# Four-network kernel on 8 cores: the last network's first product in float32r over stacked high and low parts, evicted in groups of four and three tiles

### What is the reference?

```python
x = x + conv_ref(_gn(x), ...)                 # masked 3x3 convolution, 32 hidden channels, relu, 1x1
v = _gn(x)
h = _gconv1x1(cat(v, grid), fc0_w, fc0_b)     # 4 groups of 10 channels, 256 x 256 pixels
for i in range(4):
    h = _spectral_conv(h, w1[i], w2[i]) + _gconv1x1(h, w_w[i], w_b[i])
    if i < 3:
        h = _gswish(h, betas[i])
h = _gswish(_gconv1x1(h, fc1_w, fc1_b), betas[3])   # 10 -> 128 channels per group: "fc1"
x = x + _gconv1x1(h, fc2_w, fc2_b)                  # 128 -> 2 channels per group: "fc2"
```

### What was edited?

- fc1 runs in float32r. Activations are split into a high part (rounded) and a low part (the rest), and the weights too. A "stack" for one unit and block holds, in each strip's 32 partitions, high, low, high and the two constant rows; the weights hold the matching parts, so that one product of 32 rows sums all three terms.
- Stacks are made while the last network runs: VectorE splits a unit (two operations), shuffles the high parts of a block into place (two operations of two strips), four DMAs bring the low parts, and VectorE rounds the stack in place. There are 32 stacks per image; shuffles and DMAs run three stacks ahead, rounding one.
- fc1 tiles go round a ring of seven PSUM banks, and are evicted in groups of four and three tiles in turn. fc2 sums all 12 positions of a unit in the eighth bank; VectorE adds it to the result once per unit (11 times per image, before 64).
- The weights of blocks are no longer stored and loaded again for each image. `unit(u)` is contiguous in `hmem` now. In the last spectral layer, ScalarE evicts three banks of each unit (before two) and VectorE one (before two), and VectorE makes the first stacks between its copies.

```diff
-    for k in range(NBLK):
-        inside[:, 8 + k] = (row < NBLK * WID) & (row % NBLK == k) | (row == NBLK * WID)
+    inside[:, 8] = (row // WID == 2) | (row == 31)
+    inside[:, 9] = 1.0 - 2.0 * inside[:, 8]
...
-        f2w = sb("f2w", [128, NBLK, G, 32])
+        f1w = sb("f1w", [128, G, FF], F32R); f2w = sb("f2w", [128, NBLK, G, 32])
...
+        GROUPS = [(7 * (q // 2) + 4 * (q % 2), 3 + (q + 1) % 2) for q in range(2 * TILES // 7 + 1)]
+        GROUPS = [(t, min(n, TILES - t)) for t, n in GROUPS if t < TILES]
+        NG = len(GROUPS)
+        STACKS = FFP // G
+        SLOTS = 4
...
-        def fc_bank(p, r):
-            return 4 * (p % 2) + r if r else 4 * (p % 4 in (1, 2))
-        def sum_bank(m):
-            return 7 if m == BATCHES else fc_bank(2 * m, 0)
-        def act(p):
-            if p % 4 == 2 and p >= 4 * BLOCKS:
-                return unit(2)
-            whole = (acts[:, 0:2048], acts[:, 2048:4096], belows[:, 0:2048], spare)[p % 4]
-            return whole.rearrange("p (s z) -> p s z", s=4)
-        def added(u):
-            return BATCHES if u == PU else u * (BLOCKS // 2)
-        def unit(u):
-            return hmem[:, :].rearrange("p (s z) -> p s z", s=4)[:, :, u * ROW2:u * ROW2 + ROW2]
+        SUM_BANK = 7
+        def group_with(tile):
+            return 2 * (tile // 7) + (tile % 7 >= 4)
+        def act_of_group(q):
+            return (acts[:, 0:2048], acts[:, 2048:4096], single[:, :], spare)[q % 4].rearrange("p (s z) -> p s z", s=4)
+        def act_of_tile(tile):
+            q = group_with(tile)
+            return act_of_group(q)[:, tile - GROUPS[q][0], :]
+        def unit(u, mem=hmem):
+            return mem[:, 2048 * u:2048 * u + 2048].rearrange("p (s z) -> p s z", s=4)
+        def high(u):
+            if u >= 3:
+                return unit(u % 2)
+            return xt[:, 2048 * (u % 2):2048 * (u % 2) + 2048].rearrange("p (s z) -> p s z", s=4)
+        def stack(n, h=hmem, w=work):
+            if n < 12 or n in (14, 15):
+                at = (0, 2048, 6144, 4096)[n % SLOTS]
+                return w[:, at:at + 2048].rearrange("p (s z) -> p s z", s=4)
+            return unit(2 + n % SLOTS, h)
...
+                def lows(n):
+                    u, k = divmod(n, NBLK)
+                    sp_.wait_ge(s_shuffled, i * STACKS + (n + 1))
+                    for c in range(4):
+                        sp_.dma_start(stack(n)[32 * c + WID:32 * c + 2 * WID], unit(u)[32 * c + k:32 * c + 3 * WID:NBLK]
+                                      ).then_inc(s_stack[n % SLOTS], 16)
+                for n in range(3):
+                    lows(n)
...
+                        if NBLK * u + k + 3 < STACKS:
+                            lows(NBLK * u + k + 3)
...
-                def fc1(p):
-                    n, g = divmod(p, G)
-                    u, k = divmod(n, NBLK)
-                    for r in range(4):
-                        mm = nc.tensor.matmul(PS[:, fc_bank(p, r), :], block_w[32 * r:32 * r + 32, k, g, :],
-                                              unit(u)[32 * r:32 * r + 32, g, :],
+                def fc1(q):
+                    first, count = GROUPS[q]
+                    for tile in range(first, first + count):
+                        n, g, r = tile // (4 * G), tile // 4 % G, tile % 4
+                        if tile % (4 * G) == 0:
+                            pe.wait_ge(s_round, i * STACKS + (n + 1))
+                        mm = nc.tensor.matmul(PS[:, tile % 7, :], f1w[32 * r:32 * r + 32, g, :],
+                                              stack(n, hmem_r, work_r)[32 * r:32 * r + 32, g, :],
                                               start=True, stop=True, tile_position=(32 * r, 0))
-                        if r in (0, 3):
-                            mm.then_inc(s_fc1, 1)
-                def fc2(p, bank, first):
+                    mm.then_inc(s_fc1, 1)
+                def fc2(p):
                     u, kg = divmod(p, BLOCKS)
                     k, g = divmod(kg, G)
+                    if kg == 0:
+                        pe.wait_ge(s_fo, i * PU + (u + HEAD_FO))
                     for c in range(4):
-                        mm = nc.tensor.matmul(PS[32 * c:32 * c + 32, bank, :], f2w[:, k, g, :],
-                                              act(p)[:, c, :],
-                                              start=first, stop=not first, tile_position=(0, 32 * c))
-                    return mm
+                        mm = nc.tensor.matmul(PS[32 * c:32 * c + 32, SUM_BANK, :], f2w[:, k, g, :], act_of_tile(4 * p + c),
+                                              start=kg == 0, stop=kg == BLOCKS - 1 or p == FFP - 1, tile_position=(0, 32 * c),
+                                              skip_group_check=True)
+                    if p % 2:
+                        mm.then_inc(s_fc2, 1)
                 pe.wait_ge(s_fcw, 1)
-                pe.wait_ge(s_blockw, (i + 1) * 16)
+                pe.wait_ge(s_fcsplit, 1)
                 pe.wait_ge(s_hrow, (i + 1) * (4 * PU) - 1)
                 pe.wait_ge(s_hlast, (i + 1) * PU - 1)
-                for m in range(BATCHES + 1):
-                    if m < BATCHES:
-                        if m:
-                            pe.wait_ge(s_silu, i * (2 * FFP) + (4 * m - 1))
-                        fc1(2 * m)
-                        if m > 1:
-                            pe.wait_ge(s_fo, i * BATCHES + (m - 1 + HEAD_FO))
-                        if m:
-                            pe.wait_ge(s_silu, i * (2 * FFP) + 4 * m)
-                        else:
-                            pe.wait_ge(s_hrow, (i + 1) * (4 * PU))
-                            pe.wait_ge(s_hlast, (i + 1) * PU)
-                        fc1(2 * m + 1)
-                    if m:
-                        pe.wait_ge(s_silu, i * (2 * FFP) + (4 * m + (m < BATCHES)))
-                        fc2(2 * m - 2, sum_bank(m), True)
-                        fc2(2 * m - 1, sum_bank(m), False).then_inc(s_fc2, 1)
+                fc1(0)
+                pe.wait_ge(s_hrow, (i + 1) * (4 * PU))
+                pe.wait_ge(s_hlast, (i + 1) * PU)
+                fc1(1)
+                for q in range(NG):
+                    pe.wait_ge(s_silu, i * NG + (q + 1))
+                    if q + 2 < NG:
+                        fc1(q + 2)
+                    first, count = GROUPS[q]
+                    for p in range(first // 4, (first + count) // 4):
+                        fc2(p)
...
-                            nc.scalar.activation(unit(u)[:, 0:2], PS[:, at:at + 2, :], ACT.Identity).then_inc(s_hrow, 1)
-                for s in range(2 * FFP):
-                    p, rest = divmod(s, 2)
-                    act_.wait_ge(s_fc1, i * (2 * FFP) + (s + 1))
-                    strips, bank = (slice(1, 4), fc_bank(p, 1)) if rest else (slice(0, 1), fc_bank(p, 0))
-                    nc.scalar.activation(act(p)[:, strips, :], PS[:, bank:bank + (3 if rest else 1), :],
+                            nc.scalar.activation(unit(u)[:, 0:3], PS[:, at:at + 3, :], ACT.Identity).then_inc(s_hrow, 1)
+                for q in range(NG):
+                    act_.wait_ge(s_fc1, i * NG + (q + 1))
+                    first, count = GROUPS[q]
+                    nc.scalar.activation(act_of_group(q)[:, 0:count, :], PS[:, first % 7:first % 7 + count, :],
                                          ACT.Silu).then_inc(s_silu, 1)
...
+            def split(i, u, strips=slice(0, 4)):
+                V.tensor_copy(high(u)[:, strips, :].bitcast(F32R), unit(u)[:, strips, :])
+                V.drain()
+                V.tensor_tensor(unit(u)[:, strips, :], unit(u)[:, strips, :], high(u)[:, strips, :], ALU.subtract)
+                V.drain()
+            def shuffle(i, n, half=None):
+                u, k = divmod(n, NBLK)
+                for part in (0, 1) if half is None else (half,):
+                    strips = slice(2 * part, 2 * part + 2)
+                    V.stream_shuffle(stack(n)[:, strips, :], high(u)[:, strips, :], [NBLK * (q % WID) + k for q in range(3 * WID)] + [30, 31])
+                if half != 0:
+                    V.drain().then_inc(s_shuffled, 1)
+            def rounded(i, n):
+                dve.wait_ge(s_stack[n % SLOTS], 64 * (i * (STACKS // SLOTS) + (n // SLOTS + 1)))
+                V.tensor_copy(stack(n, hmem_r, work_r), stack(n)).then_inc(s_round, 1)
...
-                    V.tensor_copy(unit(u)[:, 2:4], PS[:, at + 2:at + 4, :]).then_inc(s_hlast, 1)
+                    V.tensor_copy(unit(u)[:, 3:4], PS[:, at + 3:at + 4, :]).then_inc(s_hlast, 1)
+                    if 1 <= u <= 4:
+                        dve.wait_ge(s_hrow, i * (4 * PU) + (3 * PU + 1))
+                        V.drain()
+                        split(i, 0, slice(u - 1, u))
+                    elif 5 <= u <= 8:
+                        shuffle(i, *divmod(u - 5, 2))
+                    elif u == 9:
+                        rounded(i, 0)
+                    elif u == 10:
```

(92 more changed lines are left out.)

### What does the profiler show before the change?

The page is one execution under the profiler, slowest core; times in us unless marked ns, Lnnn a source line. Parts: engine busy times, 40 slices in busy tenths (PEclk is TensorE's granted clock), DMA queues, the critical chain, the costliest instruction groups (busy, mean ns, idle before and its releaser), DMA issues.

```text
span 2028.5 us, 66131 instructions; the slowest of 8 cores (2021.9 to 2028.5 us)
## 1 busy us (share of the span) xinstructions
PE 1947.9 (96%) x30788; PEld 778.7 (38%) x30788; DVE 924.6 (46%) x1265; ACT 1341.0 (66%) x1317; POOL 48.1 (2%) x55
## 2 busy tenths in 40 slices
PE   4799999999999999999999999999999999999998
PEld 1355542222245553222224556222223555522222
DVE  6777741222357773122156776222226677511111
ACT  1144449999824347999964443999993444499997
POOL 6100000000000000000000000000000000000000
PEclk9799999999999999999999999999999999999999
DMA  8211121221041011132123111013204111101000
GB/s 213 76 43 28 27 49 35 57 54 28 20 113 32 17 35 30 45 68 39 18 52 85 27 28 50 20 45 71 23 15 100 39 27 27 49 1 19 9 17 11
DMA packets 64267, 88.42 MB, mean 44 GB/s; under 512 B 10896, under 2 KB 60016, under 8 KB 61808
## 3 DMA queue, kind: packets, MB, share of 16 engines
q1 hardware_dynamic: 59817, 78.20, 16.7%
q10 hardware_dynamic: 4175, 5.98, 1.0%
HBM read 66.51 MB, written 17.63 MB: 41 GB/s over the span
## 4 chain that ended last, share of the span: by engine, by line
PE 90%; DVE 3%; ACT 3%; DVEq 1%; issue 1%; ACTq 0%; POOL 0%
PE PS L770 26%; PE PS L781 23%; PE PS L707 9%; PE PS L715 8%; PE PS L660 7%; PE PS L593 5%; PE PS L533 4%; PE PS L622 2%; PE PS L543 1%; ACT hmem L854 1%; PE PS L678 1%; PE PS L638 1%; PE PS L643 1%; ACT work L861 1%; DVEq L1152 0%
## 5 line engine op out<-in xcount | busy, mean ns | idle before, releaser
L861 ACT ACTIVATE work<-PS 128x512 f32<-128x512 f32 x608 | 575.4, 1028 | 43.1 <-PE PS L770 43.1
L770 PE MATMUL PS<-hmem,single 32*128 32x512 f32 x4096 | 567.1, 637 | 6.7 <-ACT work L861 4.4
L770 PEld LDWEIGHTS PS<-hmem,single 32*128 32x128 f32 x4096 | 167.3, 183 | 406.5 <-ACT work L861 114.9
L781 PE MATMUL PS<-work,f2w 128*32 128x512 f32 x2432 | 297.4, 599 | 0.0
L854 ACT ACTIVATE hmem<-PS 128x2048 f32<-128x2048 f32 x132 | 248.0, 1879 | 60.0 <-PE PS L715 44.0
L835 ACT ACTIVATE gst<-PS 128x264 f32<-128x264 f32 x80 | 29.6, 424 | 376.1 <-PE PS L638 191.1
L1227 DVE SCALAR_TENSOR_TENSOR work<-PS,work 128x512 f32<-128x512 f32 x132 | 91.3, 692 | 396.8 <-PE PS L781 396.8
L1140 DVE STREAM_TRANSPOSE work<-hmem 128x2048 f32<-128x2048 f32 x108 | 238.3, 2274 | 46.4 <-ACT hmem L854 46.4
L861 ACT ACTIVATE gst<-PS 128x512 f32<-128x512 f32 (+1 forms) x256 | 249.3, 1037 | 0.0
L715 PE MATMUL PS<-late,gst 24*128 24x256 f32 x2816 | 185.7, 396 | 0.3 <-issue 0.3
L715 PEld LDWEIGHTS PS<-late,gst 24*128 24x128 f32 x2816 | 131.4, 185 | 97.4 <-issue 76.5
(11 more groups left out here) (145 smaller groups left out, 1393.0 us busy)
## 6 DMA issues: line engine op xcount, KB each, us to landing
work<-in_x SPq DMA_DIRECT2D x161, 128.0 KB, 2.5
wspec<-in_spec_w SPq DMA_DIRECT2D x96, 90.0 KB, 2.1
hmem<-x_d SPq DMA_DIRECT2D x16, 528.0 KB
x_d<-work SPq DMA_DIRECT2D x64, 128.0 KB, 3.0
wspec<-in_spec_w SPq DMA_DIRECT2D x96, 60.0 KB, 2.1
single<-blockw_d SPq DMA_DIRECT2D x4, 768.0 KB, 4.8
work<-x_d SPq DMA_DIRECT2D x48, 64.0 KB
wspec<-x_d SPq DMA_DIRECT2D x48, 64.0 KB
```

The source lines that it names most:

```text
L770: mm = nc.tensor.matmul(PS[:, fc_bank(p, r), :], block_w[32 * r:32 * r + 32, k, g, :], unit(u)[32 * r:32 * r + 32, g, :], start=True, stop ...
L781: mm = nc.tensor.matmul(PS[32 * c:32 * c + 32, bank, :], f2w[:, k, g, :], act(p)[:, c, :], start=first, stop=not first, tile_position=(0, ...
L861: nc.scalar.activation(act(p)[:, strips, :], PS[:, bank:bank + (3 if rest else 1), :], ACT.Silu).then_inc(s_silu, 1)
```

### How fast was the old version?

| What | Value |
|---|---|
| Time, median of 3 | 2035.42 us (2029.29 to 2056.14) |
| The profiled execution: time, span of its slowest core | 2030.28 us, 2028.5 us |
| TensorE matmul busy | 1947.9 us, 96% |
| ScalarE busy | 1341.0 us, 66% |
| VectorE busy | 924.6 us, 46% |
| fc1 matmuls (L770) | 567.1 us busy |
| Silu evictions of fc1 (L861) | 575.4 + 249.3 + 155.1 us busy |
| Granted TensorE clock, mean of the slowest core | 0.992 |

### What was expected?

The prediction took ScalarE to become the bound of the last network in place of TensorE. From 2035 us it took off 114 for the pace and added 34 given back, making 1955 us, range 1915 to 2015 us.

### What happened to the run time?

Faster: a run takes 2.4% less time than it did.

The changed kernel takes 1992.54 us (median of 4 runs, 1986.87 to 2006.34), 0.976 of the kernel before (95% interval 0.973 to 0.980). It is faster, by 2.4%. The profiled execution took 1986.87 us, and its slowest core spans 1985.1 us.

The account below looks back on a forecast made before the run.

Parts of the forecast that it names:

- The pace: Last network: fc1 in float32r leaves ScalarE as the bound, 3.11 us per seven tiles, 910 us per core, 114 us less.
- What is given back: Losses set against the gain: 22 us at unit ends plus 12 us entering the last networks, 34 us in all.
- The wait for VectorE's addition at each unit end: At 44 unit ends fc2 waits for VectorE's addition before starting the next sum, 0.5 us each, 22 us.
- The entry: Start of each last network: the first stacks delay it by some 3 us per image, 12 us.
- tight but in time: VectorE's added work per 21 us unit: eight passes at 2.27 us, at most 18 us, ahead of need.
- the strongest way to the other side: VectorE falls behind, stacks late, units 24 us instead of 21, kernel near 2070 us; slower by over 2% given 0.09.
- the likeliest case: Whole kernel: 1955 us, with faster by over 2% given 0.77.

### Why was the prediction right, and where it was off?

**The pace.** The forecast said that float32r makes fc1 short enough to take TensorE off the path, and that ScalarE, evicting four and three tiles in turn, then sets 3.11 us for seven tiles, 114 us less over a core's 2048 tiles. This term was right: 28 tiles take 12.45 us in a steady stretch, and in the last image the slowest core holds that pace over sixteen such cycles (198.8 us). This is the main cause of the gain. With fc1 back in float32 on the same stacks, and everything else as changed, the mean span was 2155.3 us, against 1979.8 us for the changed kernel and 2025.9 us before; each last network took 286 to 289 us. The grouping has its share in the pace: before the change ScalarE took 3.77 us for eight tiles, evicted as one and three, which would be 965 us for the 2048 tiles instead of 910. That is an estimate from the old rows; no run has float32r with the old grouping.

**What is given back.** This is the term that missed: 34 us were predicted (22 us for waits on VectorE's additions and 12 us at the entries), and 65 us were measured within the last networks plus 6.5 us between them. In its parts:

- *The wait for VectorE's addition at each unit end, put at 22 us.* It cost next to nothing. TensorE did wait, 3.9 us in eight times in the first image, the half microsecond each that was forecast, but it had the time to spare: in the last image the slowest core's cycles of eight groups hold 12.4 us on average across its unit ends.
- *The entry, put at 12 us.* The last image's network, with no next image beside it, takes 233.8 us for 227.7 us of evictions: 6.1 us, 24 us if it is so for all four images. The first eight groups have 4.4 us of it (16.2 us from the first eviction instead of 12.4, and 0.6 us before it). TensorE waits for the rounding of the first stack, then for the first eviction, then for the second stack, and behind the first of these waits the granted clock falls to 0.5 for about 10 us. The entry also has most of the 6.5 us in between: in images 2 to 4 the first fc1 matmul starts 1.5 to 1.9 us behind the last matmul of the spectral layer, where before it started 0.2 us ahead of it, 5.7 us in all.
- *Not in the sum: late stacks, 24 us of them from one round trip.* In images 1 to 3 the next image's mean and variance go through memory as 128 stores of 4 bytes, 8.7 us to land on one core, and are read back. The low parts of the stacks, fc1's new operands of high and low parts, are moved by DMA at the same time and came up to 13 us after their issue, and VectorE, TensorE and ScalarE waited in turn. With that round trip cut to one value, in a kernel that leaves the spreading out, these three networks took 718.0 us instead of 741.6, and the ratio to the kernel before went from 0.976 to 0.960. With the round trip whole but moved to GpSimd's queue instead, the ratio stayed at 0.976: standing behind it in SP's queue is not what makes the stacks late. That the transfers meet in the DMA engines is argued, not shown. Whether the stores or the reading back do it was not separated.
- *Not in the sum: the fallen clock.* It was 0.5 (1.2 GHz) for 115.6 us in the four networks. Most of that lies at the entries and behind late stacks, where its price is mixed with theirs. But it also costs time by itself: at 375 us in the first image's network, behind a regular wait of 1.2 us and with no stack late, it fell for 6.8 us, TensorE was busy without a break, ScalarE idled 1.5 us, and the eight groups took 14.9 us instead of 12.4. Over the eight cores such cycles, with low clock and no late stack, cost 2.5 us in each network of images 1 to 3 for 5.9 us of low clock. Filler matmuls took 47 us of the low clock away and 2.4 us of the networks' time, and with the round trip cut as well, 37 us and 7.5 us; both times the stretches between the networks grew by 7 to 8 us, so the kernel gained nothing. The Trainium skill's page "TensorE: Matmul & The Clock Gate", Part 1, names these two levels and states that an idle array falls to the lower; the trace agrees, with 0.5 behind TensorE's waits of 1.7 and 3.2 us, but the clock also fell behind the regular wait of 1.2 us in some cycles and not in others.

The sum, in mean spans: 116.4 us by the pace (1027.1 - 910.7, 12.45 us for 28 tiles), less 24.4 for what image 4 loses too (6.1 us each, the entry above all), 23.6 for the round trip, 16.6 for the rest of images 1 to 3 (loads, VectorE's other work and clock, not told apart) and 6.5 between the networks, plus 1.0 before and behind them, are 46.3 us; 46.1 were measured.

**VectorE.** The forecast had it tight but in time. That was so: in the last image every stack after the first two is rounded before or just as fc1 needs it. Its passes were put at 2.27 us each, 18 us in a unit of 21, but a rounding took 1.23 us, a shuffle twice 1.35 and a split 3.5, 15.3 us in all. What was named as the strongest way to the other side, VectorE too slow and 24 us for every unit, did not come. Stacks were late, but mostly near the round trips, where VectorE itself waited for DMA; what VectorE's other work adds to the remaining 16.6 us is open.

**Time.** 1992.54 us lies within 1915 to 2015 us, 38 us above the likeliest case, and the direction was right. The gain was 2.4% where 4% was forecast. Some luck is in how near it came: the 22 us charged for the additions did not come, and so covered more than half of the 40 us that images 1 to 3 lost beyond image 4 and that the sum did not have.

### What carries over to other kernels?

When a change puts a DMA on the path between two engines, list every other transfer of that stretch, however few bytes it has. One that cost nothing while nobody waited was here one of the two largest losses, and moving it to another queue did not help. When an engine is made faster so that another sets the pace, the pace is easy to compute from pitches of back-to-back instructions; the loss sits at the entry and where other work breaks in, so compare an undisturbed instance of the stage with a disturbed one. Fillers against a fallen clock brought nothing here while the stalls stayed, and little afterwards; look at what they cost elsewhere too.

### What did the hardware show that was not expected?

- A DMA of 128 pieces of 4 bytes took 7.7 to 9.6 us to land on core 0, and one of 128 pieces of 512 bytes 3.8 to 14.4 us. Transfers of stacks issued beside them landed 11 to 13 us after their issue, whether the small pieces came from SP's queue or from GpSimd's.
- A cast on VectorE of 2048 columns took 7.98 us instead of 1.23 while a GpSimd fill of 6.93 us, started 0.03 us earlier, was under way. The Trainium skill's page "SBUF — State Buffer", section "Who interferes with whom", describes a port pair shared by VectorE and GpSimd that is held for a whole instruction; the run agrees: 6.93 us and the cast's own 1.23 us sum to 8.16, near the 7.98 measured.
- float32 matmuls of three strips cost TensorE about as much time as of four: with fc1 in float32, 2.21 us for four and three together and 1.14 us for four alone.
- At the lower clock a group's fc1 and fc2 take 2.6 us instead of 1.43, in the timeline of the changed kernel's first network. That is 5.2 us for seven tiles, more than ScalarE's 3.11, so that ScalarE waits for TensorE (start and length in us; below them the stretch as a window, its clock 0.50 and ScalarE busy for 5.27 of 6.80 us):

```profile
374.93 0.80 PE L800 MATMUL PS<-stacks_in_work,f1w 32*128 32x512 f32 x4 [1.18 <-ACT single L886]
...
377.52 0.80 PE L800 MATMUL PS<-stacks_in_work,f1w 32*128 32x512 f32 x3
...
380.97 1.88 ACT L886 ACTIVATE single<-PS 128x2048 f32<-128x2048 f32 x1 [1.15 <-PE PS L800]
...
382.29 0.50 PE L800 MATMUL PS<-stacks_in_h,f1w 32*128 32x512 f32 x3
...
383.72 0.50 PE L800 MATMUL PS<-stacks_in_h,f1w 32*128 32x512 f32 x4
...
375.00:381.80 6.80, 6.80 (x35) 1.40 (x35) 5.14 (x7) 5.27 (x4) 0.00 (x0) 0.50 0.44 86
```
